# Splitting the last weight tile, holding three tiles, and re-ordering the preparation of a block-masked product

**Profile.** How to read it: one execution, slowest core, us unless ns; L and a number is a source line. 1 busy time by engine, 2 the same in 40 slices (tenths; PEclk the granted TensorE clock), 3 DMA queues, 4 the chain that set the end, 5 groups by cost and what they waited for, 6 DMA issues and landing times.

```text
span 715.0 us, 11583 instructions
## 1 busy us (share of the span) xinstructions
PE 685.7 (96%) x4714; PEld 497.7 (70%) x4714; DVE 554.2 (78%) x644; ACT 297.1 (42%) x409; POOL 114.2 (16%) x177
## 2 busy tenths in 40 slices
PE   1799899999999999999999999999999999999998
PEld 1344446788698888888888888888885444445544
DVE  5997788999899977677767767776789898594337
ACT  4999987878435323333232323232355132100000
POOL 0000000004004212311231132122101111211100
PEclk9999999999999999999999999999999999999999
DMA  8999999999919999999999999998873989999971
GB/s 366 413 420 422 421 424 385 422 420 302 211 32 193 211 211 211 179 166 186 172 165 171 196 162 160 172 195 147 147 146 57 183 163 185 210 184 229 175 145 60
DMA packets 49963, 161.23 MB, mean 225 GB/s; under 512 B 4216, under 2 KB 4472, under 8 KB 41464
## 3 DMA queue, kind: packets, MB, share of 16 engines
q0 software_dynamic: 38528, 88.09, 67.9%
q1 hardware_dynamic: 11376, 72.41, 24.7%
q10 hardware_dynamic: 8, 0.00, 0.0%
HBM read 246.47 MB, written 2.10 MB: 348 GB/s over the span
## 4 chain that ended last, share of the span: by engine, by line
PE 74%; DVE 9%; DMA 8%; ACT 6%; issue 3%; POOL 0%; DVEq 0%; ACTq 0%; SPq 0%; POOLq 0%
PE bank L578 44%; PE bank L659 20%; PE bank L521 8%; ACT q L763 3%; DMA raw<-in_mask_t 2%; DMA raw<-in_ctx 2%; DMA ring<-in_down 1%; PE bank L675 1%; ACT raw L810 1%; DVE conv L1096 1%; DVE raw L1198 1%; DMA ring_odd<-in_up 1%; PE bank L450 1%; PE bank L524 1%; DVE stats L1008 1%
## 5 line engine op out<-in xcount | busy, mean ns | idle before, releaser
L578 PE MATMUL bank<-xc,ring 128*128 128x256 f16 x2016 | 222.4, 273 | 0.0
L578 PEld LDWEIGHTS bank<-xc,ring 128*128 128x128 f16 x2016 | 197.3, 98 | 23.3 <-issue 0.6
L578 PE MATMUL bank<-xc,ring_odd 128*128 128x256 f16 x1024 | 113.9, 273 | 0.3 <-ACT quad L938 0.3
L578 PEld LDWEIGHTS bank<-xc,ring_odd 128*128 128x128 f16 x1024 | 100.1, 98 | 12.1 <-issue 0.5
L763 ACT ACTIVATE q<-raw,small 128x2048 uint8<-128x2048 f32 x32 | 65.7, 2090 | 3.0 <-DMA raw<-in_ctx 2.8
L457 PE MATMUL bank<-conv,xt 128*128 128x512 f16 x256 | 58.0, 379 | 9.1 <-DVE conv L1096 7.3
L414 POOL DMA_DIRECT2D ring<-in_down x56 | 30.8, 552 | 162.5 <-PE bank L659 134.9
L375 POOL DMA_DIRECT2D ring<-in_gate x28 | 20.4, 727 | 219.1 <-ACT raw L810 109.0
L457 PEld LDWEIGHTS bank<-conv,xt 128*128 128x128 f16 (+1 forms) x256 | 24.6, 98 | 42.4 <-issue 11.3
L1096 DVE TENSOR_SCALAR conv<-q,small 128x2048 f16<-128x2048 uint8 x32 | 40.5, 1284 | 11.4 <-ACT q L763 10.9
L659 PE MATMUL bank<-ring,hid_c 128*128 128x512 f16 x208 | 46.2, 379 | 0.0
(11 more groups left out here) (160 smaller groups left out, 959.1 us busy)
## 6 DMA issues: line engine op xcount, KB each, us to landing
raw<-in_ctx SPq DMA_DIRECT2D x32, 1024.0 KB, 17.4
ring<-in_down POOLq DMA_DIRECT2D x56, 512.0 KB, 7.9
raw<-in_mask_t SPq DMA_DIRECT2D x16, 1024.0 KB, 11.9
raw<-in_w_t SPq DMA_DIRECT2D x15, 1024.0 KB, 10.2
ring<-in_gate POOLq DMA_DIRECT2D x28, 512.0 KB, 11.1
ring<-in_up POOLq DMA_DIRECT2D x28, 512.0 KB, 13.8
ring_odd<-in_gate POOLq DMA_DIRECT2D x26, 512.0 KB, 10.9
ring_odd<-in_up POOLq DMA_DIRECT2D x26, 512.0 KB, 12.9
```

What stands on the lines that cost most here:

```text
L578: last = nc.tensor.matmul(to[:, g * 2 * P:(g + 1) * 2 * P], w_block(n, x, p)[:, g, k, :], xc[:, c, k, :, :].rearrange("p h r -> p (h r)"), ...
```

**Starting point.**

- time before, median of 3: 715.5 us
- the profiled execution's own time, and its span: 716.84 us, 715.0 us
- TensorE busy, share of the span: 685.7 us, 96%
- VectorE busy: 554.2 us, 78%
- ScalarE busy: 297.1 us, 42%
- granted TensorE clock, every slice: 1.0 or nearly so
- stage 2 on TensorE, about: 96 to 196.5 us

**Computes.**

```python
x = x + fake_quant(layernorm(x)) @ fake_quant(ctx)                 # stage 1
# a 32 x 32 block of the weight stays where the sum of its mask is above 0
elem_mask = repeat(repeat(block_sum(mask) > 0, 32, 0), 32, 1)
x = x + layernorm(x) @ (weight * elem_mask).T                      # stage 2, weight 2048 x 2048
h = silu(layernorm(x) @ gate_w.T) * (layernorm(x) @ up_w.T)        # stage 3, 7168 wide
x = x + h @ down_w.T
```

**Patch.** The last tile is split as well, so that 14 tiles have halves. TensorE holds the last three tiles instead of two: batch 0 goes through tiles 13, 14 and 15, and batch 1 then takes its banks one by one through the three. Tile 14 gets a third buffer for its halves, over memory that stage 1 used; tile 15 uses the first. The halves of batch 0's stationary operand (x transposed) are made by VectorE during the last context tiles of stage 1, and ScalarE makes only batch 1's high half. From tile 5 on, VectorE makes the block lists of two tiles at once, and ScalarE sums the masks of the next pair between the high halves of the two tiles of a pair. The loops over tiles are written out. The weight difference T1 of the first step of stage 3 is moved from the end of stage 2's VectorE work to where T2 stood, and T2 to a place behind the last sum of quarters.

```diff
--- before.py
+++ after.py
@@ -32,7 +32,7 @@
 CTX_TILES = B * KT
 ATT_TILES = 2 * KT
 LATE = 1
-SPLIT = range(2, KT - 1)
+SPLIT = range(2, KT)
 CHUNKS = FT // 4
 DOWN_TILES = NB * CHUNKS
 HALF = FT // 2
@@ -72,6 +72,10 @@
             conv = scope.enter_context(nc.sbuf_tensor("conv", [P, CONV, D], F16))
             xt16 = scope.enter_context(nc.sbuf_tensor("xt16", [P, KT * 2 * B * P], F16))
         with ExitStack() as scope:
+            scope.enter_context(nc.sbuf_tensor("w_third_gap", [P, CONV, D], F16))
+            w_hi_third, w_lo_third = (scope.enter_context(nc.sbuf_tensor(name, [P, D], F32R))
+                                    for name in ("w_hi_third", "w_lo_third"))
+        with ExitStack() as scope:
             xc = scope.enter_context(nc.sbuf_tensor("xc", [P, 7, KH, 2, P], F16))
             m5 = scope.enter_context(nc.sbuf_tensor("m5", [P, 2, BANK], F32))
         with ExitStack() as scope:
@@ -95,8 +99,8 @@
         gs = sb("gs", [P, FT], F32)
         us = sb("us", [P, FT], F32)
         blk_tot = sb("blk_tot", [P, KT * 2], F32)
-        blk_on_t = sb("blk_on_t", [P, 2, BLK], F32)
-        blk_on = sb("blk_on", [P, NBLK], F32)
+        blk_on_t = sb("blk_on_t", [P, 4, BLK], F32)
+        blk_on = sb("blk_on", [P, 2 * NBLK], F32)
         stats = sb("stats", [P, B, NB * 6], F32)
         small = sb("small", [P, 48], F32)
         spread = sb("spread", [P, P + 4], F32)
@@ -126,6 +130,13 @@
             down_scale = scope.enter_context(nc.sbuf_tensor("down_scale", [P, D], F32))
         sb("w_region", [P, 2 * 2 * D + 2 * len(SPLIT) * B * P], F32)
         hid = [hid_a, hid_b, hid_c, hid_d]
+
+        def high_of(k):
+
+            return w_hi_third[:, :] if k == KT - 2 else w_hi[:, 0 if k == KT - 1 else k % 2, :]
+
+        def low_of(k):
+            return w_lo_third[:, :] if k == KT - 2 else w_lo[:, 0 if k == KT - 1 else k % 2, :]
 
         def col(n):
             return small[:, n:n + 1]
@@ -517,9 +528,9 @@
             def stage2_bank(k, b, j):
                 out, rows, cols = bank[4 * b + j][:, :], slice(b * P, (b + 1) * P), slice(j * BANK, (j + 1) * BANK)
                 if k in SPLIT:
-                    for xs, ws in ((xt_hi, w_hi), (xt_lo, w_hi), (xt_hi, w_lo)):
-                        last = nc.tensor.matmul(out, xs[:, k - SPLIT.start, rows], ws[:, k % 2, cols],
-                                                start=False, stop=False)
+                    for n, (xs, ws) in enumerate(((xt_hi, high_of(k)), (xt_lo, high_of(k)), (xt_hi, low_of(k)))):
+                        last = nc.tensor.matmul(out, xs[:, k - SPLIT.start, rows], ws[:, cols],
+                                                start=False, stop=k == KT - 1 and n == 2)
                     return last
                 return nc.tensor.matmul(out, xt32[:, k, rows], raw[:, (2 * k + 1) % RAW, cols],
                                         start=k == 0, stop=k == KT - 1)
@@ -554,15 +565,15 @@
             pe.wait_ge(fp32_ready, 8)
             stage2_row_tile(0, 1).then_inc(weight_used, 1)
             stage2_row_tile(1, 1).then_inc(weight_used, 1)
-            for k in range(2, KT - 2):
+            for k in range(2, KT - 3):
                 for b in range(B):
                     last = stage2_row_tile(k, b)
                 last.then_inc(weight_used, 1)
 
-            stage2_row_tile(KT - 2, 0)
-            stage2_row_tile(KT - 1, 0)
+            for k in range(KT - 3, KT):
+                stage2_row_tile(k, 0)
             for j in range(NB):
-                for k in (KT - 2, KT - 1):
+                for k in range(KT - 3, KT):
                     last = stage2_bank(k, 1, j)
                     if j == NB - 1:
                         last.then_inc(weight_used, 1)
@@ -825,8 +836,8 @@
             fp32_copies(12, 1)
 
 
-            def x_high(lo, hi):
-                nc.scalar.activation(xt_hi[:, lo - SPLIT.start:hi - SPLIT.start, :], xt32[:, lo:hi, :],
+            def x_high():
+                nc.scalar.activation(xt_hi[:, :, P:2 * P], xt32[:, SPLIT.start:SPLIT.stop, P:2 * P],
                                      ACT.Copy).then_inc(x_hi_ready, 1)
 
             def weights_high(k, m, first):
@@ -839,19 +850,29 @@
                     nc.scalar.activation(w_hi[:, m % 2, half], raw[:, 2 * m + 1, half], ACT.Copy).then_inc(w_hi_ready, 1)
 
             act.wait_ge(fp32_ready, 8)
-            x_high(SPLIT.start, 8)
+            x_high()
             weights_high(2, 2, True)
             mask_sum(3, 0, 3)
             weights_high(3, 3, True)
             mask_sum(4, 1, 0)
-            x_high(8, SPLIT.stop)
-            with act.Fori(1, KT // 4 - 1) as i:
-                for m in range(4):
-                    mask_sum(i * 4 + (m + 1), i + (m + 1) // 4, (m + 1) % 4)
-                    weights_high(i * 4 + m, m, False)
-            for k in range(KT - 4, KT - 1):
-                mask_sum(k + 1, (k + 1) // 4, (k + 1) % 4)
+            mask_sum(5, 1, 1)
+            weights_high(4, 0, False)
+            mask_sum(6, 1, 2)
+            for k in range(5, KT - 3, 2):
                 weights_high(k, k % 4, False)
+                mask_sum(k + 2, (k + 2) // 4, (k + 2) % 4)
+                mask_sum(k + 3, (k + 3) // 4, (k + 3) % 4)
+                weights_high(k + 1, (k + 1) % 4, False)
+            weights_high(KT - 3, (KT - 3) % 4, False)
+            mask_sum(KT - 1, KT // 4 - 1, 3)
+            for k in range(KT - 2, KT):
+                if k == KT - 1:
+                    act.wait_ge(weight_used, KT - 3)
+                for h in range(2):
+                    half = slice(h * D // 2, (h + 1) * D // 2)
+                    act.wait_ge(weight_ready, k * 2 + (NB - 1 + h))
+                    nc.scalar.activation(high_of(k)[:, half], raw[:, 2 * (k % 4) + 1, half],
+                                         ACT.Copy).then_inc(w_hi_ready, 1)
 
             for j in range(NB):
                 if j == NB - 1:
@@ -1180,21 +1201,41 @@
             then(vec.reciprocal(fscale, finv))
             then(vec.tensor_scalar(gs[:, :], gs[:, :], 1.0 / XSCALE, None, ALU.mult))
             vec.tensor_scalar(us[:, :], us[:, :], fscale, 1.0 / XSCALE, ALU.mult, ALU.mult).then_inc(scale_ready, 1)
-            context(*range(27, CTX_TILES))
-
-            def blocks_on(k):
-
-                dve.wait_ge(mask_read, k + 1)
-                vec.tensor_scalar(blk_on_t[:, :, :], blk_tot[:, bass.ds(k * 2, 2)].unsqueeze(2).to_broadcast([P, 2, BLK]),
+            def x_low(b, lo, hi):
+
+                dve.wait_ge(x_hi_ready, b + 1)
+                rows, parts = slice(b * P, (b + 1) * P), slice(lo - SPLIT.start, hi - SPLIT.start)
+                vec.tensor_tensor(xt_lo[:, parts, rows], xt32[:, lo:hi, rows], xt_hi[:, parts, rows].bitcast(F32),
+                                  ALU.subtract)
+
+            context(27)
+            dve.wait_ge(fp32_ready, 4)
+            vec.tensor_scalar(xt_hi[:, :, 0:P], xt32[:, SPLIT.start:SPLIT.stop, 0:P], 0.0, None,
+                              ALU.add).then_inc(x_hi_ready, 1)
+            context(28)
+            x_low(0, 2, 6)
+            context(29)
+            x_low(0, 6, 10)
+            context(30)
+            x_low(0, 10, 14)
+            context(31)
+            x_low(0, 14, 16)
+
+            def blocks_on(k, n, value):
+
+                dve.wait_ge(mask_read, k + n)
+                vec.tensor_scalar(blk_on_t[:, 0:2 * n, :],
+                                  blk_tot[:, 2 * k:2 * k + 2 * n].unsqueeze(2).to_broadcast([P, 2 * n, BLK]),
                                   0.0, None, ALU.is_gt).then_inc(mask_step, 1)
-                dve.wait_ge(mask_step, k * 2 + 1)
-                vec.transpose(blk_on[:, :], blk_on_t[:, :, :].rearrange("p c n -> p (c n)")).then_inc(mask_step, 1)
-                dve.wait_ge(mask_step, k * 2 + 2)
-
-            def mask_weights(s, lo, hi):
+                dve.wait_ge(mask_step, value + 1)
+                vec.transpose(blk_on[:, 0:n * NBLK],
+                              blk_on_t[:, 0:2 * n, :].rearrange("p c n -> p (c n)")).then_inc(mask_step, 1)
+                dve.wait_ge(mask_step, value + 2)
+
+            def mask_weights(s, lo, hi, place=0):
 
                 w = raw[:, s, :].rearrange("p (n c) -> p n c", c=BLK)[:, lo:hi, :]
-                on = blk_on[:, lo:hi].unsqueeze(2).to_broadcast([P, hi - lo, BLK])
+                on = blk_on[:, place * NBLK + lo:place * NBLK + hi].unsqueeze(2).to_broadcast([P, hi - lo, BLK])
                 vec.tensor_tensor(w, w, on, ALU.mult).then_inc(weight_ready, 1)
 
             def mask_weights_0(*banks):
@@ -1203,18 +1244,14 @@
                 for j in banks:
                     mask_weights(1, j * BANK // BLK, (j + 1) * BANK // BLK)
 
-            def masked_tile(k, round, m, in_halves=False):
-
-                blocks_on(k)
-                dve.wait_ge(raw_in[2 * m + 1], round * 16 + 16 * (1 + CTX_TILES // RAW))
-                mask_weights(2 * m + 1, 0, NBLK // 2)
-                if in_halves:
```

(63 more changed lines are left out.)

**After the run.** Slower: a run takes 0.66% more time than it did.

| | before | after |
|---|---|---|
| time, median of 6 runs | 715.79 us | 720.56 us (719.66 to 721.61) |
| ratio after/before, 95% interval | | 1.0066 [1.0056, 1.0077] |
| the profiled execution's own time, and its span | 716.84, 715.0 us | 719.66, 717.8 us |
| TensorE, VectorE, ScalarE busy | 685.7, 554.2, 297.1 us | 686.5, 556.5, 296.6 us |

A forecast was written before the change was run, and what follows sets the result against it. The prediction took stage 2 to be bound by TensorE, but feared ScalarE's order would make the pair's loop longer. Its terms summed to 715.5 + 2.6, shaded to 717.8 us, range 713.7 to 719.6, with chance 0.56 of slower.

The forecast's parts named there:

- the order of ScalarE's work in stage 2: Stage 2, from tile 5: two mask sums between a pair's high halves make its loop 11.5 us against TensorE's 10.94.
- The size of that term: End of stage 2: tile 15's first low half at 185.9 us, wanted at 180.9; stage ends 1.8 us later, near 198.3.
- The late T2: Start of stage 3: second weight difference ends 2.3 us later, at 216.4; TensorE wants it at 215.6, 0.8 us more.
- The shading: Whole kernel: the sum 715.5 + 2.6 was lowered to 717.8 us for VectorE work that may overlap better.
- the split's gain: Stage 2: splitting the last tile takes 1.4 us off TensorE over both batches; at best 2.7 us with the other gains.
- a hole ahead of tile 4: Stage 2, ahead of tile 4: smaller ScalarE and VectorE preparation closes a hole of 0.5 us.
- a wait for batch 0's norm: Stage 2: three held tiles cover the 0.8 us in which TensorE waited for batch 0's norm.

**Why the direction was right and the size wrong.**

The forecast was 717.8 us, at most 719.6; the change took the kernel from 715.79 to 720.56 us. In stage 2 weight tiles are prepared in pairs from tile 5 on: VectorE masks the weights of a tile, ScalarE makes their high half, VectorE the low half, and TensorE multiplies by both. Between a pair's two high halves ScalarE sums the masks of the next pair.

**Main cause: the order of ScalarE's work in stage 2.** The forecast said that two mask sums ahead of the second high half of a pair would make the pair's loop 11.5 us against TensorE's 10.94. That step held: the trace after has 11.48 us, with VectorE waiting 1.61 us in each of four pairs for a high half that stands behind sums needed only by the next pair. The lag adds up over these pairs, the first half of tile 15's low half comes at 185.35 us (forecast 185.9), and TensorE, which now takes batch 0 through three tiles first, waits 0.3 us for tile 12, 1.4 us for tile 14 and 2.1 us for tile 15. With a single call moved, so that one sum stands there instead of two, the kernel took 717.67 us, 2.9 us less. With one block list a tile, and each mask sum ahead of the high half of the tile before it, it took 718.07. The Trainium skill (Perfetto Trace Analysis, Tensor Engine Instruction (MATMUL, LD_WEIGHTS)) says of the other engines' queues that "ACT/DVE/GPSIMD are strict FIFO". The trace agrees: the high half of tile 8 had its first input at about 143.3 us and started at 145.0, the moment the sums were over.

**The size of that term was somewhat small.** The forecast had stage 2 end 1.8 us late; it was 2.3 us. The matmuls from tile 15 to the stage's end were priced at 0.228 us each and the transposes of batch 0 among them at 1.5. In the trace after, 18 matmuls took 4.18 us (0.232 each), the 30 ahead of them 7.17 (0.239) and the transposes 1.75.

**The late T2 was mis-sized, and this step failed.** T2 is the second of the two weight differences that VectorE makes for the start of stage 3; the change moved both to later places. The forecast let TensorE wait 0.8 us for T2 and put down nothing for the rest of VectorE's chain. The wait for T2 was 0.7 us, close to that, but VectorE has no pause in the 16 us behind it: its next products, the activation on ScalarE and a PSUM copy behind that all stayed late, and TensorE waited a second time, 1.11 us instead of 0.29. The kernel before with only this move took 717.43 us against 715.81, 1.6 us. So the term was half of what was measured.

**The shading went the wrong way.** The forecast's terms summed to 718.1 us, and 0.3 us were taken off for VectorE work that might overlap better. The trace after shows the opposite in stage 2: VectorE and ScalarE waited for each other.

**A term that was missing, probably the clock.** Stage 2's 2.3 us and the 1.7 us behind it make 4.0 of the 4.8 us. For the rest the runs' clocks give a lead: three of the changed kernel's six runs had a mean granted clock of 0.997 or 0.998, and took 720.76 to 721.61 us, the other three 719.66 to 720.35, which is 3.9 to 4.6 us above the kernel before. Of 25 runs of the kernel before none was under 0.999. The profiled run of the changed kernel has no stretch at the lower clock in stage 2, so in that kernel this is inferred from the means. With the differences put back in the changed kernel, such a stretch is in the trace.

**Where the split's gain went.** At best, 2.7 us were to be gained: 1.4 by the split of tile 15, the rest by closing a hole ahead of tile 4 and covering a wait for batch 0's norm. The hole did close: TensorE was busy in all of 120 to 130 us, 9.66 us of it before. But with batch 0 taken through three tiles first, TensorE wants tile 15's halves near 181 us, and tile 15's low half is one more for VectorE to make. Even with one mask sum moved behind the second high half, TensorE waited 2.0 us for them, and stage 2 ended 0.2 us sooner than in the kernel before, no more. In that kernel VectorE still waited 4.5 us for mask sums, so the runs don't show whether the split could pay in another order.

Putting the differences T1 and T2 back where they were didn't repair the changed kernel, 719.70 us (ratio to before 1.0058 [1.0040, 1.0077]) against 720.56: in its trace T1 (2.29 us of VectorE) stands between tile 15's last low half and batch 0's statistics, and the clock fell as well; which of the two counts in the other runs stays open.

**What to carry to other kernels.**

Where engines hand tiles to each other in a fixed order, write down the loop of one round (who waits for whom until the same place comes again) and compare it with the time that the bottleneck engine takes for the round; busy shares of 67 to 84% on ScalarE and VectorE hid a loop that was 5% too long. Work done ahead for the next round belongs behind what this round still waits for. When an instruction is moved into a stretch where its engine has no pause, price not only the first wait but each later hand-over until the engine pauses again: here the second cost about as much as the first.

**What the runs showed of the hardware that was not expected.**

TensorE's clock can fall in the middle of a full kernel. In the changed kernel with the weight differences T1 and T2 put back, TensorE, busy from 110 us on but for 0.3 us near 169.7, waited 1.4 us at 178.2, worked about 3 us and waited 2.1 us; from about 185.4 to 188.7 us the granted clock was 0.50, the lower of the two levels, 1.2 GHz. The 128x512 matmuls then started 0.427 us apart (186.06, 186.49, 186.91, 187.34) where they start 0.23 us apart at the full clock (189.20, 189.43, 189.66): some eight matmuls, about 1.6 us in all. The changed kernel had the same two waits in its profiled execution and kept 1.00; its 30 matmuls behind them took 7.17 us, where these took 8.78. The Trainium skill (TensorE: Matmul & The Clock Gate, Wait — 56ns, not 53.3ns?) gives 426.7 ns at N = 512 for the cold clock, start to start; the trace agrees, with 427 ns. Where one wait of 2.0 us was left, with one mask sum moved, three of ten runs had a mean clock of 0.997 or 0.998 and took 719.09 to 720.18 us, the others 716.99 to 718.61. With one block list a tile, and one wait of 1.8 us, it was three of ten too. In the kernel before with late differences alone, which has neither wait, none of ten was under 0.999. That the waits set the fall off is inferred from this, not shown.

The granted clock of a window can read 1.00 where the matmuls are slow. In the changed kernel's trace it reads 1.00 from 20 to 23 us, behind two waits of 7.50 and 1.41 us, but the 128x512 fp16 matmuls that start there took 634 ns (median), against 379 ns from 50 to 59 us. So the matmuls' own times are worth a look beside it.
